# Reordering low parts, residual tiles, token sums, results, setup and the last norm in a decoder layer

### Which function is being tuned?

```python
x = x + attn(layernorm(x))        # 16 heads of 32, q and k normalised, dilated window:
                                  # |i-j| <= 16 and (i-j) even; softmax; output projection
x = x + xattn(layernorm(x), ctx)  # q = .@Wq+bq, k = ctx@Wk+bk, v = ctx@Wv+bv, width 512,
                                  # softmax(q k^T) v
x = x + ffn(layernorm(x))         # silu(x@wg.T) * (x@wu.T) @ wd.T, hidden 1536, weights / 127
```

### What does the change do?

It puts work in other orders, and alters no arithmetic:

- Setup: the value projection of tile 0 comes before the row `wqb` on TensorE; the evictions, squares and weight parts of ScalarE and VectorE around it are put in another order.
- Self-attention of later groups: the fourth tile of the second norm is applied one step earlier on ScalarE, ahead of `out_hi`, and its root on GpSimd comes ahead of `out_scale`; the first query parts of the cross-attention are copied over two units in place of one.
- Cross-attention: VectorE makes `pt_l` ahead of the low parts of the context (`ct_l`, `cn_l`); the score blocks from 16 on use the other one of two banks; the residual tiles and their loads come four blocks earlier for the first three groups, and one earlier for the last; the four token sums stand at blocks 45, 48, 52 and 55 and no longer at 45 to 48.
- FFN, first iteration: the results 1, 2 and 3 stand on VectorE ahead of `dve_u4`, `dve_c12` and `dve_c21`.

```diff
@@ -78,9 +78,9 @@
...
 
     yield from (("x", 0, 0), ("x", 0, 1), ("qk", 0, 0, 0), ("x", 0, 2), ("qk", 0, 0, 1), ("x", 0, 3),
-                ("qk", 0, 0, 2), ("qk", 0, 0, 3), ("wqb",))
+                ("qk", 0, 0, 2), ("qk", 0, 0, 3), ("v", 0, 0, 0), ("wqb",))
     yield ("len", 0, 0)
-    yield from (("v", 0, 0, t) for t in range(ST))
+    yield from (("v", 0, 0, t) for t in range(1, ST))
     yield from (("kt", 0, 0), ("qt", 0, 0), ("kt", 0, 1), ("qt", 0, 1), ("bq",), ("bk",))
     for s in range(NS):
@@ -550,10 +550,10 @@
...
                     if n in (2, 3, 4, 5) and more:
                         root1(s + 1, n - 2)
+                    if n in (6, 7, 8, 9) and s:
+                        root2(s - 1, n - 6)
                     if n in (6, 9, 13):
                         out_scale(group(s, n // 4 - 1))
-                    if n in (6, 7, 8, 9) and s:
-                        root2(s - 1, n - 6)
                     if n == 7:
                         mask(s, 8)
@@ -660,9 +660,9 @@
...
 
             norm1(0, 0)
-            norm1(0, 1)
             part_hi(0)
             turned("x", 0, 0, xt_h, x_hi)
+            norm1(0, 1)
             part_hi(1)
             part_hi(2)
@@ -676,12 +676,13 @@
...
             part_hi(WQ)
             squares(0, 0, 2)
+            v_tile(0, 0, 0)
+            squares(0, 0, 3)
             part_hi(WK)
-            squares(0, 0, 3)
+            v_tile(0, 0, 1)
             for k in range(DK):
                 part_hi(SECOND + k)
-            for t in range(3):
-                v_tile(0, 0, t)
+            v_tile(0, 0, 2)
             product_hi(0)
             v_tile(0, 0, 3)
@@ -719,6 +720,8 @@
...
                             squares(s + 1, 0, t)
                         if n == 10:
+                            if s:
+                                norm2(s - 1, 3)
                             out_hi(group(s, 1))
                         if s:
@@ -730,20 +733,21 @@
...
                             out_hi(group(s, 2))
                     if s == NS - 1:
-                        if n in (FIRST - 1, FIRST, FIRST + 2):
-                            cross.act_ct(act, (n - FIRST + 2) // 2 if n >= FIRST else 0)
+                        if n in (FIRST, FIRST + 2):
+                            cross.act_ct(act, (n - FIRST + 2) // 2)
                         for j in context_parts(s, n):
                             cross.act_scores(act, j)
...
                     if n in (3, 4, 5, 6) and more:
                         norm1(s + 1, n - 3)
-                    if n in (7, 8, 9, 10) and s:
+                    if n in (7, 8, 9) and s:
                         norm2(s - 1, n - 7)
-                    if s == NS - 1 and n == FIRST - 2:
+                    if s == NS - 1 and FIRST - 2 <= n < FIRST:
                         wait_filled(act, ("v", s, 1, ST - 1))
-                        cross.act_query(act, 0, 0)
-                        cross.act_query(act, 0, 1)
+                        cross.act_query(act, 0, n - FIRST + 2)
+                    if s == NS - 1 and n == FIRST - 1:
+                        cross.act_ct(act, 0)
                     if n == 7:
                         exp(s, 8)
@@ -941,10 +945,10 @@
...
             part_lo(WQ)
             qk_tile(0, 0, 2)
+            qk_tile(0, 0, 3)
             square_sums(0, 0, 2)
+            square_sums(0, 0, 3)
             part_lo(WK)
-            qk_tile(0, 0, 3)
-            square_sums(0, 0, 3)
             wait_filled(dve, ("wqb",))
             V.tensor_copy(wqb_row[:], bank(("wqb",))).then_inc(dve_freed, 1)
@@ -1206,10 +1210,11 @@
...
             project_qk(0, 0, 2)
             project_qk(0, 0, 3)
+            project_v(0, 0, 0)
             pe.wait_ge(set_lo, WQ + 1)
             bias_row(("wqb",), 0, q_h, q_l)
             leave(("len", 0, 0))
-            for t in range(3):
+            for t in range(1, 3):
                 project_v(0, 0, t)
             pe.wait_ge(set_lo, WK + 1)
@@ -1403,7 +1408,7 @@
...
 
     def s_bank(j):
-        return ring.bank(("c", j)) if j < CK else work[:, j % 2, :]
+        return ring.bank(("c", j)) if j < CK else work[:, (j + 1) % 2, :]
 
     def shift_bank(g):
@@ -1420,7 +1425,8 @@
...
     RESULT_AT = {CK * (g + 1) + 1 + t: ST * g + t for g in range(NS - 2) for t in range(ST)}
     RESULT_AT.update({CK * (NS - 1) + i: ST * (NS - 2) + t for t, i in enumerate((2, 4, 6, 9))})
-    RESIDUAL_AT = {CK * (g + 1) - 3 + t: ST * g + t for g in range(NS) for t in range(ST) if g < NS - 1 or t < 3}
+    RESIDUAL_AT = {CK * (g + 1) - (7 if g < NS - 1 else 4) + t: ST * g + t for g in range(NS) for t in range(ST)}
+    TOKENS_AT = {45: 0, 48: 1, 52: 2, 55: 3}
 
     def accs(j):
@@ -1467,7 +1473,7 @@
...
             if j in (2, CK + 2):
                 load_q(sp, j // CK + 2)
-            if j % CK == CK - 4:
+            if j % CK == 8 and j < NSL - CK or j == NSL - 5:
                 for t in range(ST):
                     load_xr(sp, j // CK * ST + t)
@@ -1532,11 +1538,9 @@
...
             if j == 40:
                 ffn.pool_roots(pool)
-            if j == 45:
+            if j in TOKENS_AT:
                 pool.wait_ge(sc_ready, NSL)
-            if 45 <= j < 49:
-                ffn.pool_tokens(pool, j - 45)
-        pool_residual(pool, NT - 1)
+                ffn.pool_tokens(pool, TOKENS_AT[j])
         ffn.pool_rest(pool)
 
@@ -1710,12 +1714,12 @@
...
                 for d in range(DK):
                     dve_out(dve, g - 1, d)
+            if j + 1 < NSL:
+                dve_probs(dve, j + 1)
             if j in CT_AT:
                 dve_ct(dve, CT_AT[j])
             if j in CN_AT:
                 dve_cn(dve, CN_AT[j])
-            if j + 1 < NSL:
-                dve_probs(dve, j + 1)
             if i == CK - 4 and g + 1 < NS:
                 dve_shift(dve, g + 1)
@@ -1764,7 +1768,7 @@
...
             out = s_bank(j)
             if j < CK + 2:
-                ring.wait_last(pe, j % 2)
+                ring.wait_last(pe, (j + 1) % 2)
             else:
                 pe.wait_ge(sc_copied, j - 1)
@@ -2414,21 +2418,21 @@
...
                 dve_weights(dve, 2 * it + 2, 0)
             dve_add(dve, it - 1, 0)
+            if it == 0:
+                results[1]()
             dve_u4(dve, it, 0)
             if it == 0:
-                results[1]()
+                results[2]()
             dve_add(dve, it - 1, 1)
             if more:
...
             dve_c12(dve, it, 0)
             if it == 0:
-                results[2]()
+                results[3]()
             dve_add(dve, it - 1, 2)
             if more:
                 dve_weights(dve, 2 * it + 2, 2)
             dve_c21(dve, it, 0)
-            if it == 0:
-                results[3]()
             dve_add(dve, it - 1, 3)
             if it == HB - 4:
```

### What did one profiled run look like?

How to read it: one execution, slowest core, us unless ns; L and a number is a source line. 1 busy time by engine, 2 the same in 40 slices (tenths; PEclk the granted TensorE clock), 3 DMA queues, 4 the chain that set the end, 5 groups by cost and what they waited for, 6 DMA issues and landing times.

```text
span 1198.2 us, 17223 instructions
## 1 busy us (share of the span) xinstructions
PE 1155.4 (96%) x6432; PEld 937.0 (78%) x6432; DVE 833.6 (70%) x1292; ACT 549.0 (46%) x862; POOL 512.1 (43%) x443
## 2 busy tenths in 40 slices
PE   6999999999989999999999997999999998999998
PEld 5877778777767878888888885877788887888886
DVE  6666675684684645666567687664899878777775
ACT  5345454455363445644545444553434445444431
POOL 1256765665663302233124248241445842444431
PEclk9899999999989999999999998999999999999999
DMA  8011010210134443234244331222411111411101
GB/s 290 10 28 45 10 63 1 80 36 28 45 111 142 153 146 125 107 106 152 95 149 141 131 117 61 84 75 81 165 53 54 53 54 62 167 54 53 53 18 71
DMA packets 53570, 103.88 MB, mean 87 GB/s; under 512 B 4848, under 2 KB 17136, under 8 KB 52464
## 3 DMA queue, kind: packets, MB, share of 16 engines
q1 hardware_dynamic: 53488, 102.78, 25.2%
HBM read 85.99 MB, written 16.78 MB: 86 GB/s over the span
## 4 chain that ended last, share of the span: by engine, by line
PE 80%; DVE 8%; POOL 4%; issue 4%; ACT 4%; ACTq 0%; DVEq 0%; POOLq 0%
PE work L189 15%; PE work L190 14%; PE work L191 14%; PE score L189 4%; PE score L190 4%; PE score L191 4%; PE score L2520 4%; PE score L2522 4%; PE score L2521 4%; PE score L1161 2%; PE work L2520 2%; PE work L2522 2%; PE work L2521 2%; PE score L1175 1%; PE work L1114 1%
## 5 line engine op out<-in xcount | busy, mean ns | idle before, releaser
L1515 POOL TENSOR_TENSOR x_acc<-x_acc,x_pr 128x512 f32<-128x512 f32 x56 | 76.5, 1366 | 197.3 <-ACT x_pr L1577 197.3
L2193 POOL TENSOR_TENSOR hid<-fg,hid 128x512 fp32r<-128x512 f32 x48 | 84.4, 1779 | 106.5 <-ACT hid L2260 106.5
L508 POOL TENSOR_TENSOR probs<-probs,band 128x544 f32<-128x544 f32 (+1 forms) x64 | 90.6, 1417 | 85.8 <-ACT probs L639 85.6
L189 PE MATMUL score<-pt_h,cn_h 128*128 128x512 f32 x256 | 102.8, 401 | 9.5 <-DVE pt_l L1683 9.5
L189 PE MATMUL work<-x_q_h,ct_h 128*128 128x512 f32 x256 | 100.3, 392 | 0.9 <-ACT xs L660 0.9
L190 PE MATMUL score<-pt_l,cn_h 128*128 128x512 f32 x256 | 101.0, 394 | 0.0
L191 PE MATMUL score<-pt_h,cn_l 128*128 128x512 f32 x256 | 100.8, 394 | 0.0
L191 PE MATMUL work<-x_q_h,ct_l 128*128 128x512 f32 x256 | 99.7, 389 | 0.0
L190 PE MATMUL work<-x_q_l,ct_h 128*128 128x512 f32 x256 | 99.6, 389 | 0.0
L189 PE MATMUL work<-wqkv_h,xt_h 128*128 128x512 f32 (+1 forms) x256 | 94.0, 367 | 3.0 <-DVE qk L848 1.5
L2520 PE MATMUL score<-fxt,w_hl 128*128 128x512 f32 x236 | 92.3, 391 | 1.5 <-DVE fxt L2347 0.8
(11 more groups left out here) (254 smaller groups left out, 3158.5 us busy)
## 6 DMA issues: line engine op xcount, KB each, us to landing
ct_raw<-in_ctx_t SPq DMA_DIRECT2D x32, 512.0 KB, 4.6
cn_raw<-in_ctx_n SPq DMA_DIRECT2D x32, 512.0 KB, 3.7
w_stage<-in_wg_t SPq DMA_DIRECT2D x12, 512.0 KB, 3.9
w_stage<-in_wu_t SPq DMA_DIRECT2D x12, 512.0 KB, 3.9
wd_raw<-in_wd_t SPq DMA_DIRECT2D x12, 512.0 KB, 3.7
x_in<-in_x SPq DMA_DIRECT2D x16, 256.0 KB, 2.8
xs<-in_x SPq DMA_DIRECT2D x4, 1024.0 KB, 5.4
x_scratch<-xs SPq DMA_DIRECT2D x4, 1024.0 KB, 4.7
```

Of the source, the lines that this page charges most:

```text
L189: pe.matmul(out, hi_s, hi_m, start=first, stop=False)
L508: PL.tensor_tensor(probs[:, n % 2, :, 0:w], probs[:, n % 2, :, 0:w], band[:, c0:c0 + w].unsqueeze(1).to_broadcast([P, HPG, w]), ALU.mult). ...
L1515: nc.gpsimd.tensor_tensor(acc[:], acc[:], pr[:, j % 2, :], ALU.add).then_inc(acc_done, 1)
L2193: PL.tensor_tensor(hid[:, q, 1, :], g[:, q, :], hid[:, q, 0, :].bitcast(F32), ALU.subtract).then_inc(hidl_done, 1)
```

### How long did it take before?

| what | before |
|---|---|
| median of 3 runs | 1200.0 us |
| lowest, highest | 1197.25, 1200.04 us |
| the profiled execution: its own time | 1199.97 us |
| the profiled execution: its span | 1198.2 us |
| PE busy | 1155.4 us (96%) |
| DVE busy | 833.6 us (70%) |
| ACT busy | 549.0 us (46%) |
| POOL busy | 512.1 us (43%) |
| share of PE in the chain that ended last | 80% |

### What was predicted before the run?

TensorE was taken to bound the kernel, 1155.4 of 1198.2 us. Terms 4.5 + 2 + 1 + 3 + 2.4 + 2 gave 14.9 us, taken as 13 since waits return only in part: 1187 us, between 1180 and 1195.

### What happened to the run time?

Change in run time: -0.3%.

| what | before | after |
|---|---|---|
| median | 1199.51 us (11 runs) | 1194.82 us (11 runs) |
| lowest, highest | 1194.49, 1200.33 us | 1192.47, 1198.24 us |
| ratio, 95% interval | | 0.997 (0.9958 to 0.9983) |
| profiled execution: time, span | 1199.97, 1198.2 us | 1194.49, 1192.8 us |
| PE busy | 1155.4 us | 1153.9 us |

The account below looks back on a forecast made before the run.

Parts of the forecast that it names:

- Low parts first: Cross-attention's last blocks: making pt_l ahead of ct_l and cn_l shortens the loop a little, 1 us.
- The step that failed: Cross-attention blocks 44 to 49: spreading GpSimd's token sums and residual tiles returns 4.5 us of pt_l wait, 2 us of clock.
- The link that the forecast gave for it: Cross-attention blocks 44 to 49: GpSimd's token sums and residual tiles alternate with x_acc, on which the next exponential waits.
- strongest way to the other side: Blocks 40 to 44: residual tiles delay x_acc, pt_l wait moves, later token sums delay FFN transposes; 1204 us; slower 0.02.
- Results ahead of sums: First FFN iteration: result 1 ahead of product 4's sums removes the 2.1 us xr wait and much clock loss, 3 us.
- The last norm: Last norm: TensorE's wait there goes, giving 2.4 us.
- The other score bank: Cross-attention, score blocks 16 on: using the other bank gives under 1 us.
- Setup: 2 us net: Setup: value tile 0 fills waits for wq_l and qk, 1.4 and 1.5 us; Wk's low part comes about 1 us later.

### Why was the prediction wrong?

The forecast was 1187 us (1180 to 1195) for 1200.0 before; the change gave 1194.82 against 1199.51 us, a ratio of 0.997 (0.9958 to 0.9983). The direction was right. The size was not: the gain was 4.7 us for a forecast of 13. That the time still lies just inside the range is luck: other parts of the change gained more than forecast.

The main cause: of the change's three new orders in the last blocks of the cross-attention one gains and two lose, and they cancel. Low parts first is worth about 6 us: with it alone put back the changed kernel took 1200.73 us, and the stretch of TensorE from block 43 of the cross-attention to the first product of the FFN 97.60 us for 91.22. (With the two moves on GpSimd undone it is worth about 5 us: 1193.72 us without it, 1188.79 with it.) The two moves on GpSimd cost as much: with residual tiles and token sums at their old blocks and all else changed the kernel took 1188.79 us (ratio 0.992, 0.9904 to 0.9937), and the stretch 85.69 us. With the old order of the low parts the two moves cost the same: 1200.73 us with them, 1193.72 without. The means is seen in the trace: VectorE operations with two SBUF inputs stood still until a GpSimd operation beside them had ended, and TensorE waited for them.

Point by point:

- The step that failed: spreading GpSimd's work was to give half of the 9.5 us wait for pt_l, and 2 us of clock, 6.5 us together. It was a loss of about 6 us. The forecast read a full GpSimd (15.45 of 20 us) beside a waiting TensorE as the cause, and its sum priced only what the moved work left, not what it would meet. The moves put the residual tiles beside the last maxima (1.77 and 1.74 us for 0.68; TensorE waited 2.5 us ahead of block 44) and the fourth token sum beside pt_l (2.85 us; a wait of 2.0 us at block 56). The 5.5 us between the stretches of the changed kernel and of the one with both moves undone fall in four parts: 2.7 us lost by block 44, 0.5 us won from there to block 50, 2.2 us lost to block 56, and 1.2 us to the FFN. The 0.5 us are all that stands for the forecast relief, and less than the scatter of one profile. TensorE's waits in the stretch are 9.6 us with the moves and 6.6 without; under the old order of the low parts they are 15.1 with and 9.7 without. The clock was not won back: 0.93 and 0.84 in the stretches 700 to 720 and 720 to 740, after 1.00 and 0.91 before.
- The link that the forecast gave for it, that the next exponential waits for the sum of the probabilities (x_acc), is not seen in the trace of the kernel before: all waits of the exponential (L1577) from 700 to 810 us, 47.3 us, end on VectorE's subtraction (L1679). What stretched there was pt_l itself, on which TensorE waits and behind which the next subtraction stands: 1.74 to 2.07 us in blocks 47 to 50 in place of 0.68, beside GpSimd's token sums and x_acc. Waits, and then one such pair, of the kernel before:

```profile
ACT x_pr L1577 <- DVE x_s L1679: 42.5, 17, 4.0
ACT x_pr L1577 <- DVE x_s_more L1679: 4.8, 4, 2.5
```

```profile
734.59 2.07 DVE L1683 TENSOR_TENSOR pt_l<-x_pr,pt_h 128x512 fp32r<-128x512 f32 x1 [1.35 <-ACT pt_h L1581]
```

```profile
733.74 2.37 POOL L2161 TENSOR_TENSOR tn<-fxn,tn 128x1024 f32<-128x1024 f32 x1
```

- Low parts first shorten the loop a little, 1 us. The direction was right, the size far too small: 5.9 us in the median. The forecast gave no working for the 1 us. Before, VectorE stood still at the pieces of context until ScalarE had copied their high part cn_h, 60.3 us in all, while pt_l stood behind them, and in blocks 44 to 63 no scores fill TensorE meanwhile. In the changed kernel VectorE waits for cn_h 1.9 us in all, and waits for pt_l's own input instead (68.7 us for 9.4). At one such block late in the cross-attention it was 2.90 us from the start of cn_h to the next subtraction before, and 2.30 us after.
- The residual tiles stand beside roots and weight sums, x_acc falls behind, the pt_l wait only moves. This was named as the strongest way to the other side, with 1204 us. The place was right. The means was not x_acc but VectorE's own operations, and the loss was outweighed by the other terms.
- Results ahead of sums: 3 us. It gave 4.0 us in the trace; with the results put back alone the kernel took 1199.39 us, 4.6 us more. The wait of 2.1 us and the clock of 0.81 for 9 us behind it both went, 3.8 us together.
- The last norm gives its 2.4 us. It gave 0.7: the wait is still there at 1.7 us. No run tested this one alone.
- The other score bank, under 1 us. The wait of 0.9 us ahead of the score blocks is gone. That wait ended on a query tile (xs) of ScalarE, and the change moves the copies of the first query parts as well, so no run shows which of the two removed it.
- Setup: 2 us net. The trace shows 1.6 us by the second group. The waits for wq_l (1.4 us) and VectorE's qk (1.5) went, as said, and with them those for xt_l (1.2) and wqb_row (0.3). Against them 1.4 us came for the second normalised tile, 0.9 for wk_l and 1.5 for the transposes of q and k. These waits account for 0.6 us of the 1.6; the rest is open. The clock behind the setup differs between executions, but not between these two: 0.89 from 45 to 75 us in both. In the seven profiled kernels that share the new setup the first weighted block starts between 449.43 and 452.53 us (453.67 in the one of before), with that clock between 0.94 and 0.83.

The sum of 14.9 us missed by about 12.5 us on the GpSimd moves (a gain of 6.5 forecast, a loss of about 6), won 5 back on the low parts and 1 on the results, and lost about 2 on the norm and the setup. That leaves about 6 us, where the two traces give 5.6 and the medians 4.7.

The mechanism of the failed step is the one in the Trainium skill, "SBUF — State Buffer", section "Who interferes with whom". It bears on pt_l, cn_l and the maxima, which read two SBUF tensors, beside GpSimd operations that read SBUF. The traces agree: pt_l of block 56 took 0.69 us free of GpSimd and 2.85 us under a token sum.

### What carries over to other kernels?

A busy helper engine beside a waiting main engine is not yet the cause; ask which single operation the waiting one was released by, and take out one suspect at a time, as orders that are changed together can cancel. Before moving elementwise work on GpSimd, look at what VectorE runs in the new place: in these traces two-input SBUF operations there were extended by as much of the GpSimd operation as was left, which costs little where VectorE waits anyway and shows in the time where TensorE waits for VectorE. In an in-order program put the operation that the next step needs ahead of one that still waits for another engine, even when the first then takes longer: here, with this order alone changed, pt_l rose from 821 to 1107 ns in the mean and the kernel gained about 6 us.

### What did the runs show of the hardware that was not expected?

- VectorE's busy time rose by 29 us (833.6 to 862.9) on the same instructions, while TensorE waited less (35.3 us for 39.6). On VectorE busy time includes standing still for GpSimd, so it is no measure of work.
- The blocking goes both ways: the first token sum took 2.39 us before, and 2.86 us in the changed kernel, where it starts at 725.69 and pt_l still runs to 726.29; the residual tiles took from 1.47 to 2.27 us there.
- TensorE's clock is lower behind the setup though it is shown as busy for all of it: 0.59 from 52 to 60 us of the kernel before, during and behind the 40 matmuls of one column each, which start at 50.5. How long it stays low differs between profiled executions of the same code there. The mean from 45 to 75 us was 0.94 where the cross-attention's first weighted block started at 449.43 us, 0.89 at 450.56 and 451.21, and 0.83 at 451.65 to 452.53, so this goes with most of the scatter in that start.
